# Attention groups on eight cores: the loads of Q and K issued behind the stores of the sums and the next group's first maxima

**Profile.** One profiled execution on the slowest core, in us unless ns is written; L12 is line 12 of the kernel. 1 busy time (PEld: TensorE's weight loads), 2 busy tenths in 40 slices (PEclk: granted clock), 3 DMA queues, 4 the chain that ended last, 5 costly groups with the idle time before them and its releaser, 6 DMA issues.

```text
span 607.9 us, 8481 instructions; the slowest of 8 cores (591.1 to 607.9 us)
## 1 busy us (share of the span) xinstructions
PE 542.6 (89%) x2880; PEld 374.0 (62%) x2880; DVE 443.2 (73%) x1245; ACT 261.9 (43%) x593; POOL 182.4 (30%) x234
## 2 busy tenths in 40 slices
PE   1889899999778599979879798997999889999997
PEld 0668688888554355545445454654554668878885
DVE  4698897987789578748747577675782578888765
ACT  4431443313333276746547465674677631212100
POOL 7015263453872803112111221202122402301101
PEclk9999899999896889979979799898999999999999
DMA  7613024068689700806508062260220030200010
GB/s 232 140 34 69 3 68 141 19 188 158 177 170 233 132 3 2 141 17 119 107 6 143 16 123 38 45 107 9 71 95 19 7 120 4 69 2 35 2 43 27
DMA packets 27131, 47.59 MB, mean 78 GB/s; under 512 B 3336, under 2 KB 19568, under 8 KB 25552
## 3 DMA queue, kind: packets, MB, share of 16 engines
q1 hardware_dynamic: 26704, 46.95, 33.3%
q0 software_dynamic: 384, 0.10, 0.1%
HBM read 29.77 MB, written 16.91 MB: 77 GB/s over the span
## 4 chain that ended last, share of the span: by engine, by line
PE 63%; DMA 17%; DVE 9%; ACT 3%; SPq 3%; issue 3%; POOL 2%; POOLq 0%; DVEq 0%; ACTq 0%
PE ps_upper L476 18%; PE ps_lower L476 14%; DMA Qop<-mT 14%; PE ps_upper L1264 10%; PE ps_upper L1280 8%; PE ps_lower L1247 8%; DVE ps_lower L1144 2%; SPq L1037 2%; ACT W L1208 2%; DMA Vraw<-v 1%; PE ps_upper L464 1%; PE ps_lower L464 1%; DMA rawE<-in_L_ffn_We_dram 1%; PE ps_lower L1356 1%; DVE part L878 1%
## 5 line engine op out<-in xcount | busy, mean ns | idle before, releaser
L1144 DVE CUSTOM_DVE_ANT_0 ps_lower<-ps_lower,mask 128x256 f32<-128x256 f32 (+7 forms) x256 | 188.4, 786 | 80.5 <-PE ps_lower L1247 78.6
L1208 ACT ACTIVATE W<-ps_upper 128x512 f32<-128x512 f32 (+3 forms) x384 | 164.6, 498 | 100.6 <-PE ps_upper L1264 98.3
L1264 PE MATMUL ps_upper<-Qop,Kop 128*128 128x512 f32 (+2 forms) x384 | 128.1, 396 | 24.3 <-DMA Qop<-mT 23.7
L1247 PE MATMUL ps_lower<-Kop,Qop 126*128 126x512 f32 (+2 forms) x384 | 120.3, 391 | 8.1 <-DVE mx L1144 7.0
L1264 PEld LDWEIGHTS ps_upper<-Qop,Kop 128*128 128x128 f32 x384 | 70.2, 198 | 85.6 <-ACT W L1208 48.0
L1125 POOL TENSOR_SCALAR_AFFINE_SELECT W<-W 128x512 f32<-128x512 f32 x64 | 40.6, 635 | 217.6 <-ACT W L1208 217.6
L476 PE MATMUL ps_lower<-We,xTa 128*128 128x512 f32 x384 | 96.0, 406 | 0.0
L1247 PEld LDWEIGHTS ps_lower<-Kop,Qop 126*128 126x128 f32 x384 | 72.9, 207 | 37.0 <-DVE mx L1144 24.3
L476 PE MATMUL ps_upper<-We,xTc 128*128 128x512 f32 x384 | 92.8, 398 | 0.0
L1280 PE MATMUL ps_upper<-W,V 128*32 128x512 f32 (+3 forms) x768 | 83.2, 516 | 1.3 <-POOL W L1125 1.2
L476 PEld LDWEIGHTS ps_lower<-We,xTa 128*128 128x128 f32 x384 | 73.4, 194 | 17.1
(11 more groups left out here) (139 smaller groups left out, 561.4 us busy)
## 6 DMA issues: line engine op xcount, KB each, us to landing
Qop<-q_split SPq DMA_DIRECT2D x16, 512.0 KB, 7.4
q_split<-part SPq DMA_DIRECT2D x16, 256.0 KB, 3.1
k_split<-part SPq DMA_DIRECT2D x16, 256.0 KB, 3.9
Kop<-k_split SPq DMA_DIRECT2D x8, 512.0 KB, 11.4
Kop<-k_split SPq DMA_DIRECT2D x16, 256.0 KB, 13.1
o_sums<-O SPq DMA_DIRECT2D x32, 68.0 KB
Xa<-in_L_attn_x_dram SPq DMA_DIRECT2D x4, 512.0 KB, 5.7
rawE<-in_L_ffn_We_dram SPq DMA_DIRECT2D x8, 256.0 KB, 6.2
```

What stands on the lines that cost most here:

```text
L1144: dve.tensor_tensor_reduce(tile, tile, m.mask[:, S - w:S], 1.0, LOWEST, ALU.add, ALU.max, m.mx[:, item:item + 1]).then_inc(s.maxed, 1)
L1208: act.activation(m.W[r % SLOTS][:, h, c0:512], s.psS[(r * HG + h) % 3][:, c0:512], ACT.Exp, scale=float(DK) ** -0.5).then_inc(s.exps, 1)
L1247: ins = pe.matmul(s.psM[:, to:to + cols], m.Q[n][0:MAX_ROWS, item // HALF, h, qt % 4 * P:(qt % 4 + 1) * P], m.K[n][0:MAX_ROWS, h, c:c + co ...
L1264: pe.matmul(s.psS[row % 3][:, c:512], K[:, h, kt * P:(kt + 1) * P], Q[:, j, h, c:512], start=True, stop=True).then_inc(s.scores, 1)
```

**Timings so far.**

| | before |
|---|---|
| median of 3 runs | 611.1 us (611.01 to 613.88) |
| profiled execution | 609.58 us, span of its slowest core 607.9 us |
| spans of cores 0 to 7 | 595.8, 607.4, 591.1, 607.9, 597.5, 601.5, 595.9, 603.7 us |
| busy on core 3 | PE 542.6 us (89%), DVE 443.2 us (73%), ACT 261.9 us (43%), POOL 182.4 us (30%) |
| chain that ended last | PE 63%, DMA 17% (Qop<-mT 14%), DVE 9% |
| core 1, 225 to 440 us | TensorE waits 17.3 us for Qop<-mT, granted clock 0.93 |
| core 3, 225 to 440 us | granted clock 0.94 |
| core 7, 225 to 440 us | TensorE waits 10.5 us for Qop<-mT, granted clock 0.90 |

**Task.**

```python
x = x + 0.5 * ffn(layernorm(x))      # 8 experts, the top 2 of each token, gates
x = x + attention(layernorm(x))      # below
x = x + 0.5 * ffn(layernorm(x))
# attention: x is (16, 1024, 256), 16 heads of 16
Q, K, V = split_heads(x @ Wq.T + bq), split_heads(x @ Wk.T + bk), split_heads(x @ Wv.T + bv)
Q, K = rope(Q), rope(K)
scores = where(causal, einsum('bhqd,bhkd->bhqk', Q, K) * scale, NEG_INF)
attn = einsum('bhqk,bhkd->bhqd', softmax(scores), V)
return concat_heads(attn) @ Wo.T + bo
```

**Patch.** In groups 1 to 5 SyncE issues the loads of Q and K last in the group's step, behind the stores of the previous group's sums, the load of V where there is one, and the load of the first half of the next group's maxima. The wait ahead of the loads moves with them.

```diff
         self.sp_load_maxima(sp, g, 1)
-        if 0 < g < ALL_GROUPS - 2:
-            sp.wait_ge(s.exps, (g * s.R) * HG)
-            self.sp_load_qk(sp, g + 2)
         if g > 0:
             self.sp_store_sums(sp, g - 1)
         if hg == 2 and b + 1 < B:
@@
             self.sp_load_v(sp, b + 1)
         if g + 1 < ALL_GROUPS:
             self.sp_load_maxima(sp, g + 1, 0)
+        if 0 < g < ALL_GROUPS - 2:
+            sp.wait_ge(s.exps, (g * s.R) * HG)
+            self.sp_load_qk(sp, g + 2)
```

**Predicted.** TensorE was taken to bound groups 1 to 5, stopping once per group for late maxima. Core 7: 603.7 - 10.5 = 593 us, less some 6 of clock, 587, plus about 3 outside the span: 590 us, range 579 to 601.

**Effect.** Run time went down by 3.1%.

The kernel takes 592.83 us (592.16 to 593.62) after the change and 611.06 us before it, a ratio of 0.9692 (95% interval 0.9659 to 0.9725), 18.2 us less. The profiled execution took 592.16 us, and its cores' spans lie between 588.2 and 590.4 us, where those of before spread from 591.1 to 607.9 us.

A forecast was written before the change was run, and what follows sets the result against it.

The forecast's parts named there:

- What held TensorE: Groups 1 to 5, first score row of the next group: TensorE waits for late maxima (L1037); core 3 loses 19.1 us.
- Why it was late: Ahead of the maxima: four 17-row stores (272 KB) largely on one engine, 13 us at some 20 GB/s, after its Q/K share.
- That the later Q and K cost nothing: Q and K start at about 251 us, land by some 266, first wanted after maxima issued near 278: delay free.
- The core that sets the end: Core 7, 603.7 us with only 10.5 us of waits, will probably set the end: 593 us before clock gains.
- The clock: Clock lost after each stop partly returns: some 6 us on core 7, at most 13 us on core 3.
- The 3 us that I had added outside the span: Time outside core 7's span: about 3 us added to 587 us, for a forecast of 590 us.

**Why the prediction was right, and where its terms missed.**

**What held TensorE: right.** I had predicted from the trace that in attention groups 1 to 5 TensorE stops before the next group's first scores, because the small load of the turned maxima into the Q operand lands late. It is two transfers, one for each of two rows, and I had read the slower of them as a half. In the first of these steps the slower one lands in 3.4 us after the change and in 17.0 us before it, and on all eight cores the waits, 4.8 to 19.1 us per core, are gone. The kernel went from 611.06 to 592.83 us, ratio 0.9692 (0.9659 to 0.9725). I had forecast 590 us, and a range of 579 to 601.

**Why it was late: right, and shown.** I had taken the stretch in which 0.06 of the DMA engines moved 24 GB/s for the four stores of the sums, of 17 rows each, on one engine. The main cause of the gain is that the maxima no longer stand behind 2 MB of Q and K and, after them, that tail on one engine. With the order of before kept and only each store cut into 16 rows and 1 row, the kernel took 593.53 us, and the stretch at one engine was not in the trace. With the order of before and the stores alone moved last it took 593.1 us. So Q and K ahead of the maxima are not too much alone, and the change shows the same of the stores: their 272 KB drain in about 13 us. With the order of the change and the stores issued twice it took 613.29 us, no better than before. The order of the two matters as well. With the stores first, Q and K second and the maxima last, all the bytes were ahead of the maxima and the kernel still took 593.79 us, where I had expected 603 to 611: from the first transfer of the step to the landing it took 22.1 us and not 26.1. It is Q and K first and the tail on one engine after them that comes too late. That the tail costs less while the other engines still fetch is my reading of the DMA shares and was not tried by itself.

**That the later Q and K cost nothing: right.** I had moved the loads of the group after next behind the maxima. Issued from 255.5 us on, they took 11.6 us to land in the median, and no wait of TensorE for them appeared. I had said that they start at 251 and land by 266 us; they started 4.5 us later and landed by about 270 us. Most of that is that the core had reached that step later, at a lower clock: core 3 issued the maxima at 254.1 us and not at 250.7.

**The core that sets the end: not core 7, but by 0.3 us.** I had expected core 7, not core 3, to set the end, since it waits only 10.5 us. Its span fell from 603.7 to 590.1 us, 13.6 us, and core 1 ended last with 590.4 us. In the other three timed executions it was core 2 or core 3. With the waits gone the eight cores of the profiled execution end within 2.2 us of each other.

**The clock: the term that was mis-sized.** I had given core 7 some 6 us of clock back besides its waits, for a span of 587 us; its gain beyond the waits was 13.6 - 10.5 = 3.1 us. Cores 4, 5 and 6 got 3.5, 2.7 and 2.7 us more than their waits. I had read core 7's 0.90 as clock lost after its stops. Most of it was a stretch at granted clock 0.81, to about 333 us, in which TensorE had no pause to blame: it was there from 220 to 240 us with TensorE busy for 20.00 of 20 us, ahead of the changed steps, and it is there after the change too. What a long stop costs beyond its length is in these rows of before, core 3 (window, length, engines with TensorE first, granted clock, DMA share, GB/s); a stop of 4.2 us ends at 268.3 us:

```profile
266.00:268.00 2.00, 0.00 (x0) 0.00 (x0) 0.00 (x0) 0.00 (x0) 0.00 (x0) 0.80 0.05 21
268.00:270.00 2.00, 1.67 (x4) 1.38 (x5) 0.00 (x0) 0.84 (x2) 0.00 (x0) 0.50 0.00 0
...
272.00:274.00 2.00, 2.00 (x10) 1.71 (x7) 0.54 (x1) 1.42 (x3) 0.52 (x1) 0.50 0.00 0
274.00:276.00 2.00, 2.00 (x13) 1.42 (x15) 2.00 (x5) 1.72 (x6) 0.24 (x2) 1.00 0.00 0
```

For 5.7 us after the stop TensorE works at the lower level of 1.2 GHz, and then at 2.4 GHz again; that is up to 2.8 us of its work at full clock. Core 7's stops were shorter, and only the longest, of 3.2 us, shows in its clock: 0.76 and not 0.81 from 300 to 320 us, which is 1 us. Another 1.3 us of its 3.1 lie ahead of the changed steps: it issued the transfer of the maxima just before the first changed one at 242.95 us after the change and at 244.22 us before. The last 0.8 us are not accounted for; that the engines behind TensorE fill up again after a stop is likely, but was not tried. The 3 us that I had added outside the span were 592.16 - 590.4 = 1.8 us, so the two errors cancel in part.

**Cores 1 and 3: clock gained after the stops, and clock lost to the 0.81 stretch.** For core 3 I had offered up to 19.1 us of waits and up to 13 us of clock, 32 us. It gained 17.7 us. Its profiled execution of before ran at 1.00 between the stops, where that of after ran at 0.81 to about 335 us. By its issue of the maxima at 254.1 us it was 3.4 us behind the time of before, 250.7 us. A group takes 288.77 - 254.30 = 34.5 us between two issues of the maxima at 0.81 and 417.75 - 386.83 = 30.9 us at 1.00, on core 1 after the change, so the 81 us from 254 to 335 us cost some 81 x (1 - 30.9 / 34.5) = 8 us more. Together that is some 12 us, an estimate, and without them the gain would have been some 30 us of the 32 offered. Core 1 gained 17.0 us with waits of 17.3; it was 254.3 - 249.6 = 4.7 us behind by the same point, and the same working gives some 30 us. In 13 further executions of the kernel before, whose cores mostly had a mean clock of 0.91 to 0.93, against 0.93 after the change, the median was 612.25 us, so the gain does not come from the clock of one execution.

**What to carry to other kernels.**

When a small transfer on the critical path lands many times later than its like, look at the DMA share just ahead of its landing: 0.06 is one engine of sixteen, and what has a row count like 17 is the suspect. Give the small load a place ahead of bulk that nobody waits for soon, or cut the odd store: 16 rows and 1 row gave the same 18 us here. When two orders of transfers are compared, write down when each engine starts which piece, since the same bytes took 22.1 us to the landing of the maxima with the one-engine tail first, and 26.1 us with it behind the bulk.

**What the hardware showed that I had not expected.**

- Stores of 17 rows moved 17 to 27 GB/s at a DMA share of 0.06, and cutting them into 16 + 1 rows removed the stretch altogether.
- A third granted clock, 0.81, between the two levels of 1.2 and 2.4 GHz: after the change on all cores from 220 to about 333 us, with TensorE busy for 110.00 us of the 110 up to 330 us. It ended at about 333 us on core 7 before the change too, though the two kernels were then at different work. The Trainium skill, "TensorE: Matmul & The Clock Gate", section "Seeing it yourself", describes a peak-current limiter that grants 13/16 of the clock when three or more cores of a die run dense matmuls. The 0.81 agrees with 13/16, and eight busy cores with its condition. The trace does not agree that it holds while the load lasts: from 340 to 360 us TensorE is busy for 19.81 us of 20 on core 7, at 1.00. What starts and what ends the stretch was not tried and stays open.
- Cores that run the same program on the same shapes waited 4.8 to 19.1 us in all for the same loads. Without the waits their spans lie within 2.2 us of each other.
